# Attention probabilities made directly by key: a second score product in place of the transposes

### Which function is being tuned?

```python
scores = jnp.einsum('bhqd,bhkd->bhqk', q, k) / math.sqrt(D_K)
scores = jnp.where(mask == 0, NEG, scores)
attn = jax.nn.softmax(scores, axis=-1)
out = jnp.einsum('bhqk,bhkd->bhqd', attn, v)
...
routed = routed + cw[:, E_MLP:E_MLP + 1] * x
routed = routed + cw[:, E_MLP + 2:E_MLP + 3] * x
routed = routed + cw[:, E_MLP + 3:E_MLP + 4] * jax.nn.relu(x)
...
return routed + SHARED_SCALE * shared
```

### What was edited?

The scores are still made by query, but only their maxima are read. The maxima of all 16 heads are written twice into one tile, transposed once on TensorE, and split into two bf16 parts. Then the scores are made again with keys on the partitions, and a further product with 0/1 weights takes the maxima off inside the same accumulation. ScalarE's exponential reads that result in PSUM and writes the probabilities in the layout that the value product needs. The subtraction, the transposes of the probabilities and the copy of the transposes go. The score banks are free again when the exponential is done.

Beside that, a scaled copy of the mixture's input moves from ScalarE and GpSimd into two VectorE instructions on the accumulator at the end of each group, a bias is added to the input in place, the cross mask is loaded in a second layout, and the lists of all five engines and the table of the three shared banks are put in another order.

```diff
             def exponentials(ph, rr, g):
                 n = NUMBER[ph, g, rr]
-                act.wait_ge(shift_done, n + 1)
-                nc.scalar.activation(prob[:, n % 2, :], prob[:, n % 2, :], ACT.Exp).then_inc(exp_done, 1)
-
-            def copy_probT(ph, rr, g):
-                n = NUMBER[ph, g, rr]
                 act.wait_ge(turned, n + 1)
                 if n >= 2:
                     act.wait_ge(pv_done, n - 1)
-                nc.scalar.activation(probT[:, n % 2, :], PAIR[n % 2][:].rearrange("p a c -> p (a c)"),
-                                     ACT.Copy).then_inc(copied, 1)
+                nc.scalar.activation(probT[:, rr, :], PAIR[rr][:].rearrange("p a c -> p (a c)"), ACT.Exp).then_inc(exp_done, 1)
...
-            def soften(ph, rr, g):
+            def maxima(ph, rr, g):
                 n = NUMBER[ph, g, rr]
...
+                nc.vector.tensor_reduce(out=rowmax[ph][:, 2 * rr:2 * rr + 2, 0], in_=PAIR[rr][:].rearrange("p a (h k) -> p a h k", k=SEQ),
+                                        op=ALU.max, axis=AX_X).then_inc(max_done, 1)
+                if rr:
...
+                    nc.vector.tensor_copy(rowmax[ph][:, :, 1], rowmax[ph][:, :, 0]).then_inc(max_twice, 1)
...
+            def split_maxima(ph, g):
+
+                psum = spare("mx" + ph, g)
+                dve.wait_ge(maxT_done[ph], g + 1)
+                if g >= 1:
+                    dve.wait_ge(turned, NUMBER[ph, g - 1, 1] + 1)
+                nc.vector.tensor_copy(top_part[ph][:], psum[:, 0:P]).then_inc(part_step[ph], 1)
+                dve.wait_ge(part_step[ph], g + 1)
+                nc.vector.scalar_tensor_tensor(out=parts[ph][:], in0=top_part[ph][:], scalar=const[:, C_HEAD + 1:C_HEAD + 2],
+                                               in1=psum[:, 0:P], op0=ALU.mult, op1=ALU.subtract).then_inc(parts_ready[ph], 1)
...
-            def turn_probs(ph, rr, g):
-                n = NUMBER[ph, g, rr]
-                pe.wait_ge(exp_done, n + 1)
-                for j in range(8):
-                    last = nc.tensor.transpose(PAIR[n % 2][:, j // 4, (j % 4) * P:(j % 4 + 1) * P],
-                                               prob[:, n % 2, j * P:(j + 1) * P], ident)
-                last.then_inc(turned, 1)
+            def turn_maxima(ph, g):
+                bank_free("mx" + ph, g)
+                pe.wait_ge(max_twice, NUMBER[ph, g, 0] // 2 + 1)
+                mm(spare("mx" + ph, g)[:, 0:P], rowmax[ph][:].rearrange("q r t i -> q (r t i)"), ident,
+                   start=True, stop=True, is_transpose=True).then_inc(maxT_done[ph], 1)
+
+            def scores_by_key(ph, g):
...
+                pe.wait_ge(max_done, NUMBER[ph, g, 1] + 1)
+                if ph == "S":
+                    for j in range(2):
+                        for r, c in TILES:
+                            mm(bank(r, c), neg["S"][rows_of(r), j],
+                               pick_S(r, j).rearrange("r (u q) -> r u q", u=1).broadcast_to([TILE, PAIRS * HR, SEQ]), start=j == 0, stop=False)
+                else:
+                    for r, c in TILES:
+                        mm(bank(r, c), neg_keys[rows_of(r), g], pick_keys[rows_of(r)].rearrange("r p u b q -> r (p u b q)"), start=True, stop=False)
+                for p in range(PAIRS):
+                    for hp in range(2):
+                        for b in range(2):
+                            for r, c in TILES:
+                                at, to = (2 * p + b) * SEQ, p * TOK + hp * P + b * SEQ
+                                mm(bank(r, c)[:, to:to + SEQ], ka[rows_of(r), slot(ph, g), 2 * hp + c, 2 * p + b, :],
+                                   qT[ph][rows_of(r), g % 2, at:at + SEQ], start=False, stop=False)
+                pe.wait_ge(parts_ready[ph], g + 1)
+                for p in range(PAIRS):
+                    for hp in range(2):
+                        for r, c in TILES:
+                            to = p * TOK + hp * P
+                            last = mm(bank(r, c)[:, to:to + P], sel[rows_of(r), p * HR + 2 * hp + c], parts[ph][rows_of(r)],
+                                      start=False, stop=p == 1 and hp == 1)
+                            if p == 1 and hp == 1 and c == 1 and r % 2:
+                                last.then_inc(turned, 1)
...
             def add_passes(g):
                 pool.wait_ge(pass_ready, g + 1)
                 again(pool, "rest", g, out_ready)
-                nc.gpsimd.tensor_tensor(rest(g), pass_x(g), pass_r(g), ALU.add).then_inc(rest_step, 1)
-                pool.wait_ge(rest_step, g + 1)
-                nc.gpsimd.tensor_tensor(rest(g), rest(g), xnew(g), ALU.add).then_inc(rest_ready, 1)
+                pool.wait_ge(xnew_ready, g + 1)
+                nc.gpsimd.tensor_tensor(rest(g), pass_r(g), xnew(g), ALU.add).then_inc(rest_ready, 1)
...
             def finish(g):
                 psum = spare("acc", g)
                 dve.wait_ge(acc_done, g + 1)
+                dve.wait_ge(cw_ready, g + 1)
+                for p in range(PAIRS):
+                    part = psum[:, p * P:(p + 1) * P]
+                    last = nc.vector.scalar_tensor_tensor(out=part, in0=z["4"](g)[:, p], scalar=c46(g)[:, p:p + 1], in1=part,
+                                                          op0=ALU.mult, op1=ALU.add)
+                last.then_inc(pass_step, 1)
+                dve.wait_ge(pass_step, g + 1)
```

More of the change, by code:

```diff
@@ L125, in slots @@
             return slice(g % 2, 3 + g % NB, 2 + g % NB - g % 2)
-        rowmax = sb("rowmax", [P, 2, 16])
-        prob = sb("prob", [P, 2, 1024])
+        rowmax = {ph: sb(f"rowmax_{ph}", [P, ROWS, 4, PAIRS * HR]) for ph in "SC"}
+        top_part = {ph: sb(f"top_part_{ph}", [P, P], BF16) for ph in "SC"}
+        parts = {ph: sb(f"parts_{ph}", [P, P], BF16) for ph in "SC"}
+        tile_id, one_of = sb("tile_id", [P, TILE]), sb("one_of", [P, PAIRS * HR])
+        sel = sb("sel", [P, PAIRS * HR, SEQ], BF16)
         probT = sb("probT", [P, 2, 1024])
@@ L155, in program @@
         hidT = ring("hidT", "hidc", [PAIRS, 2, P])
-        pass_x, pass_r = ring("pass_x", "pass", [PAIRS, P]), ring("pass_r", "pass", [PAIRS, P])
+        pass_r = ring("pass_r", "pass", [PAIRS, P])
         rest = ring("rest", "rest", [PAIRS, P])
@@ L349, in _ @@
             spread_keys(4)
+            load_mix()
+            load_ffn()
             spread_keys(5)
@@ L393, in clear_picks @@
                 fill(pick["C"][:], 0.0)
+                for ph in "SC":
+                    fill(rowmax[ph][:], 0.0)
                 fill(msk_c[:], 1)
+                fill(msk_keys[:], 1)
                 pool.sem_inc(picks_zero, 1)
@@ L544, in _ @@
+            scales("4", 0)
+            shifts("3", 1)
             roots("S", 5)
-            shifts("S", 5)
[L546 to L551, removed]
+            residual("C", "S", row("g1"), res1_b[:], 3)
+            residual_self(7)
+            residual("3", "C", row("g2"), res2_b[:], 2)
+            layer_output(1)
@@ L584, in _ @@
+            add_passes(1)
+            residual("3", "C", row("g2"), res2_b[:], 4)
             layer_output(3)
@@ new lines, in picks_of_maxima @@
+            def picks_of_maxima():
+                dve.wait_ge(const_loaded, 16)
+                nc.vector.tensor_reduce(out=tile_id[:], in_=ident.rearrange("p (r i) -> p i r", i=TILE), op=ALU.add, axis=AX_X).then_inc(sel_step, 1)
+                dve.wait_ge(sel_step, 1)
+                nc.vector.tensor_tensor(one_of[:], tile_id[:, 0:PAIRS * HR], tile_id[:, PAIRS * HR:2 * PAIRS * HR], ALU.add).then_inc(sel_step, 1)
+                dve.wait_ge(sel_step, 2)
+                for u in range(2):
+                    nc.vector.tensor_copy(pick_keys[:, :, u], tile_id[:, 0:BATCH].rearrange("p (a b q) -> p a b q", a=PAIRS, q=1).broadcast_to([P, PAIRS, 2, SEQ]))
+                nc.vector.tensor_copy(sel[:], one_of[:].rearrange("p (i k) -> p i k", k=1).broadcast_to([P, PAIRS * HR, SEQ])).then_inc(sel_ready, 1)
@@ L779, in _ @@
             moments("pre", x_all[:, 2], 2)
+            queries("S", 0)
             moments("pre", x_all[:, 3], 3)
-            queries("S", 0)
+            maxima("S", 0, 0)
+            maxima("S", 1, 0)
             moments("pre", x_all[:, 4], 4)
-            soften("S", 0, 0)
-            soften("S", 1, 0)
+            split_maxima("S", 0)
+            moments("pre", x_all[:, 5], 5)
             queries("S", 1)
+            heads_out("S", 0)
+            maxima("S", 0, 1)
+            maxima("S", 1, 1)
@@ L801, in _ @@
-            soften("C", 0, 0)
-            soften("C", 1, 0)
+            queries("S", 3)
+            maxima("S", 0, 2)
+            maxima("S", 1, 2)
+            heads_out("S", 1)
+            split_maxima("S", 2)
+            moments("pre", x_all[:, 6], 6)
+            queries("C", 0)
+            maxima("C", 0, 0)
+            maxima("C", 1, 0)
+            split_maxima("C", 0)
+            moments("pre", x_all[:, 7], 7)
+            post_moments("S", 1)
             heads_out("S", 2)
```

(347 more changed lines are left out.)

563 lines of the change are left out of this document (251 added, 312 removed), and 36 rows, old and new, of the table SPARE.

### Where does the old version spend its time?

How to read it: one execution, slowest core, us unless ns; L and a number is a source line. 1 busy time by engine, 2 the same in 40 slices (tenths; PEclk the granted TensorE clock), 3 DMA queues, 4 the chain that set the end, 5 groups by cost and what they waited for, 6 DMA issues and landing times.

```text
span 240.9 us, 7630 instructions
## 1 busy us (share of the span) xinstructions
PE 208.3 (86%) x2882; PEld 170.4 (71%) x2882; DVE 169.3 (70%) x487; ACT 182.3 (76%) x363; POOL 147.1 (61%) x293
## 2 busy tenths in 40 slices
PE   0596999888988899999999999997999989958983
PEld 0365777575866778778797877886889777836872
DVE  1318987493974858569698898989877486766451
ACT  4566879648778777784989998799889878867670
POOL 7778724006302053052748597899798899999485
PEclk9999999979999799999999999999999999996599
DMA  6655410110001001000001000000000000000002
GB/s 162 184 181 164 142 50 0 46 46 0 3 3 46 0 3 46 3 5 0 3 3 35 11 4 3 1 3 4 3 0 24 1 23 24 1 0 24 3 22 65
DMA packets 13596, 8.08 MB, mean 34 GB/s; under 512 B 3192, under 2 KB 13304, under 8 KB 13560
## 3 DMA queue, kind: packets, MB, share of 16 engines
q1 hardware_dynamic: 12504, 7.07, 9.9%
q10 hardware_dynamic: 1056, 0.53, 0.8%
HBM read 4.45 MB, written 1.05 MB: 23 GB/s over the span
## 4 chain that ended last, share of the span: by engine, by line
PE 50%; ACT 14%; POOL 13%; issue 10%; DVE 8%; DMA 1%; SPq 1%; POOLq 1%; ACTq 0%; DVEq 0%
PE bankS L1411 7%; PE bankO L1431 6%; PE bankM L1531 5%; PE bankM L1554 4%; PE bankM L1484 4%; PE bankS L1401 4%; PE bankM L1521 3%; DVE rowmax L639 3%; PE bankM L1443 3%; ACT prob L992 3%; PE bankM L1471 3%; PE bankM L1503 2%; ACT probT L999 2%; PE bankM L1578 2%; DVE prob L643 2%
## 5 line engine op out<-in xcount | busy, mean ns | idle before, releaser
L639 DVE TENSOR_REDUCE rowmax<-bankS 128x16 f32<-128x1024 f32 x32 | 38.9, 1216 | 16.9 <-PE bankS L1401 16.9
L992 ACT ACTIVATE prob<-prob 128x1024 f32<-128x1024 f32 x32 | 33.5, 1055 | 8.8 <-DVE prob L643 8.7
L643 DVE TENSOR_TENSOR prob<-bankS,rowmax 128x1024 f32<-128x1024 f32 x32 | 39.2, 1225 | 1.1
L999 ACT ACTIVATE probT<-bankS 128x1024 f32<-128x1024 f32 x32 | 31.7, 1020 | 6.2 <-PE bankS L1411 5.9
L1411 PE MATMUL bankS<-const,prob 128*128 128x128 f32 x256 | 33.4, 278 | 1.5 <-ACT prob L992 1.4
L1431 PEld LDWEIGHTS bankO<-vbd,probT 128*64 128x64 f32 x1024 | 31.6, 138 | 3.7 <-issue 3.6
L1431 PE MATMUL bankO<-vbd,probT 128*64 128x18 f32 x1024 | 33.4, 212 | 0.1
L1411 PEld LDWEIGHTS bankS<-const,prob 128*128 128x128 f32 x256 | 28.9, 144 | 5.0 <-ACT prob L992 4.0
L436 POOL TENSOR_TENSOR root_S<-mv_S,const 128x2 f32<-128x2 f32 x8 | 5.6, 705 | 27.6 <-DVE mv_S L660 27.3
L1554 PE MATMUL bankM<-wgu_sb,z4T 128*128 128x256 f32 x64 | 19.8, 440 | 1.2 <-ACT z4T L1089 0.5
L1521 PE MATMUL bankM<-x2T,w_sb 128*128 128x256 f32 x64 | 16.7, 391 | 0.4 <-ACT x2T L1074 0.4
(11 more groups left out here) (153 smaller groups left out, 516.8 us busy)
## 6 DMA issues: line engine op xcount, KB each, us to landing
ka<-kT SPq DMA_DIRECT2D x30, 64.0 KB, 1.9
x_all<-x SPq DMA_DIRECT2D x8, 128.0 KB, 3.1
ctx_sb<-ctx SPq DMA_DIRECT2D x8, 128.0 KB, 3.6
out<-y_out SPq DMA_DIRECT2D x8, 128.0 KB, 1.8
rows<-rows_d SPq DMA_DIRECT2D x1, 640.0 KB, 3.9
w_sb<-w SPq DMA_DIRECT2D x2, 256.0 KB, 3.1
const<-const_d ACTq DMA_DIRECT2D x1, 136.0 KB, 2.8
ka<-kT ACTq DMA_DIRECT2D x2, 64.0 KB, 2.2
```

Source lines behind the costliest of these rows:

```text
L639: nc.vector.tensor_reduce(out=rowmax[:, b, :], in_=sc, op=ALU.max, axis=AX_X).then_inc(max_done, 1)
L643: nc.vector.tensor_tensor(prob[:, b, :].rearrange("p (h k) -> p h k", k=SEQ), sc, rowmax[:, b, :].rearrange("p (h k) -> p h k", k=1).broad ...
L992: nc.scalar.activation(prob[:, n % 2, :], prob[:, n % 2, :], ACT.Exp).then_inc(exp_done, 1)
L999: nc.scalar.activation(probT[:, n % 2, :], PAIR[n % 2][:].rearrange("p a c -> p (a c)"), ACT.Copy).then_inc(copied, 1)
```

### How long did it take before?

| what | value |
|---|---|
| time, median of three | 241.46 us |
| the profiled execution's own time | 242.72 us |
| its span | 240.9 us |
| TensorE, products / weight loads | 208.3 us (86%) / 170.4 us (71%) |
| VectorE | 169.3 us (70%) |
| ScalarE | 182.3 us (76%) |
| GpSimd | 147.1 us (61%) |
| chain that ended last | TensorE 50%, ScalarE 14%, GpSimd 13%, VectorE 8% |

### Faster or slower?

Change in run time: +10.3%.

| | before | after |
|---|---|---|
| time, median | 241.51 us (241.44 to 241.83) | 267.85 us (265.88 to 270.22) |
| ratio to before | 1 | 1.1026 (1.0973 to 1.108) |
| span of the profiled execution | 240.9 us | 264.4 us |
| first scores start | 17.0 us | 23.4 us |
| last scores start | 174.4 us | 200.9 us |

The kernel is 10% slower. (Ratios leave out an execution more than 1.5% above the fastest of its kernel, here that of 270.22 us.) By these landmarks (the first and last start of the first score product) the start costs 6.4 us, the attention stretch between them grows by 20.1 us (157.4 to 177.5), and the tail gives 3.0 us back.

The account below looks back on a forecast made before the run. TensorE was taken to bound the kernel where attention runs; its work stays about level, while savings on VectorE and ScalarE and shorter bank holds cut its idle time and waits, 4 to 9 us off: 235 us, range 226 to 250.

Parts of the forecast that it names:

- the sum for TensorE: Per group and phase, TensorE's added work sums to 1.9 us against 1.88 us of transposes removed, so about level.
- The strongest other way: On TensorE, eight tiles' weight loads do not hide: 1.25 us more per unit, 20 us, ending near 255 us; slower 0.22.
- That start and tail stay: TensorE's idle time at the kernel's start and tail was to stay, while that in the middle should shrink; no size given.
- the gain on the other engines: VectorE loses a 39.2 us subtraction and gets back roughly 15 us; ScalarE loses one of two passes, about 32 us.
- 4 to 9 us off: Whole kernel: the estimated time saved, through less TensorE idle time in the middle and fewer of its waits.
- The shorter hold of the score banks: Score banks held for a shorter chain: over 2 us per unit drops out, under 1 us comes in.

### Why was the prediction wrong?

I forecast 235 us, with 226 to 250 as the range, and it took 267.85.

**The main cause is the supply of instructions to TensorE.** Making the scores by key takes 64 f32 products for each group and phase (a unit) on 32-row, 64-column tiles, 128 pairs of weight load and product, with 32 maxima products behind them. Eight tiles run side by side, so 128 pairs are through in 1.30 us, 5 ns per instruction, and 256 instructions are used up in that time. In eight places TensorE then stood still for 1.2 to 2.2 us, 13.2 us in all, with nothing in flight and no engine to wait for, and each time it went on 1.2 to 1.5 us after the end of a 16 KB transfer. Behind five of the breaks the granted clock fell to half, for 20.5 us in all. With sixteen wide products, which take 1.29 us but 32 pairs, the kernel took 239.49 us: 28.4 us less, and 1.8% faster than the kernel before. With 64 products of a quarter of the columns it took 269.1 us, as long as ever. With three times the columns, 22 us more work on TensorE, it took only 270.05 us. So neither TensorE's streaming nor the bare count explains the loss; instructions in a dense run do. No record names the block that a break waits for, but the count does: from break to break TensorE had taken 768, 512 or 1,280 instructions, always whole multiples of the 256 of one block, and the same holds for every such wait between 15 and 205 us with a quarter and with three times the columns.

The Trainium skill, page "Runtime: NRT & Kernel Launch", section "Instruction fetch mechanics", says that each engine streams its instructions in blocks of 16 KiB, 256 instructions, over a queue of its own, and that a boundary between blocks is mostly hidden, because instructions are dispatched more slowly than they are filled in. The trace agrees on the block (0.70 MB in 43 packets, and breaks whole multiples of 256 instructions apart) and disagrees on the rest: at 5 ns per instruction the boundary was not hidden.

**The step that failed** was the sum for TensorE: eight tiles side by side, 62 ns per round of eight, 1.9 us per unit, so that its work stays level. Its size was off a little: a round took 81 ns (1.30 us by 16), and an undisturbed unit 2.09 us in cross-attention and 2.49 us in self-attention, against 1.9 to 2.2 us for the transposes that it replaced. That alone did not make the kernel slower, as the wide products show, which keep this time. What the sum put at nothing was the delivery of some 340 instructions within those 1.9 us, and it cost the breaks, 13.2 us, and the half clock behind them. I counted the pairs and never asked how many instructions had come in so short a time before: the 64 head products and loads that I took the pace from were 128 instructions in 1.98 us, 15 ns each, three times as slow. The densest 256 instructions anywhere in the trace took 4.3 us before the change and 1.3 us after it (3.4 us with the wide products, 2.4 us with three times the columns).

**The strongest other way** that I named, weight loads that do not hide and 20 us more work for TensorE, has the right direction and the wrong mechanism. The 128 pairs took 1.30 us with the loads overlapped (in one such stretch of 1.30 us products and loads were each busy for all of it), and the time was lost while TensorE had no load and no product at all.

**That start and tail stay** was wrong as well. The new lists put the self mask and the clearing of values on GpSimd, and the 0/1 tables on VectorE, ahead of the first normalisation. The kernel after, in order of time (start, us, engine, line), on VectorE, GpSimd and TensorE:

```profile
5.89 0.47 DVE L689 BATCH_NORM_STATS2 stats_pre<-x_all 128x6 f32<-128x128 f32 x2
...
9.73 0.23 POOL L439 TENSOR_SCALAR root_pre<-mv_pre 128x2 f32<-128x2 f32 x1 [0.19 <-DVE mv_pre L693]
...
23.39 1.03 PE L1423 MATMUL bankS<-ka,qT_S 32*64 32x256 f32 x32
```

The same three stood at 3.77, 4.72 and 16.97 us before. I had read the diff of the lists and not followed their first entries. With the first entries put back on top of the wide products the kernel took 235.62 us in place of 239.49, so up to 3.9 us of the late start reach the end.

**What held in part:** the gain on the other engines, "4 to 9 us off". ScalarE's busy time fell by 35.4 us (about 32 forecast) and VectorE's by 16.7 (24 forecast). The tail became 3.0 us shorter, and with supply and start both relieved the kernel took 235.62 us, 3% under the kernel before (ratio 0.9689). This is no version to use, since the wide products are not the scores; it shows where the forecast gain went. The shorter hold of the score banks did not come with the change: from a unit's first score product to the end of the ScalarE pass that frees the banks the median was 9.6 us before and 10.1 us after; with the wide products it was 8.8 us.

### What carries over to other kernels?

Count TensorE's instructions per microsecond, not only its columns, when large products are replaced by many small ones on tiles: packing makes small products cheap to stream, and here it made them run faster than they were fetched. Compare the densest run that the change makes with long runs that the trace already shows (here 340 instructions in 2 us against 128 in 2 us), and price what lies beyond as unknown. Idle time that is put down to "issue" in the middle of a run of equal instructions, with a 16 KB transfer just before it and whole multiples of 256 instructions from one break to the next, is the sign; fewer and wider products are the cure to try. (Other work between the products may do it too; no run here shows that.) And follow the first entries of a reordered list: what stands ahead of the first tokens delays everything.

### What did the runs show of the hardware that I had not expected?

- A break of 1.2 to 2.2 us in a dense run ended 1.2 to 1.5 us after the end of a 16 KB transfer, eight times out of eight, and the breaks lie whole multiples of 256 instructions apart.
- The clock adds to the cost: after five of the eight breaks the granted clock went to 0.50 (1.2 GHz) 0.5 to 1.8 us after TensorE's return, 20.5 us in all, though TensorE was busy again by then; after the other three it stayed at 2.4 GHz. With the first entries of three lists put back alone, nine breaks of over 1 us (12.8 us) left only 6.8 us at half clock, and that execution took 257.47 us.
- Pairs of a 64-column load and a short f32 product on eight tiles of 32 by 64 ran at 10 ns per pair (1.30 us by 128), and hardly faster with a quarter of the columns (23.8 in place of 26.2 us in all). The Trainium skill, page "TensorE: Matmul & The Clock Gate", section "Wait — 56ns, not 53.3ns?", gives about 25 ns as the least distance between the starts of two products; on tiles this trace shows less.
- 22 us of added work on an engine that was 84% busy cost 2.2 us, because it took away 8.9 us of the engine's own waits and the 20.5 us at half clock.
